# First attention: a unit's maxima spread by two matmuls with ones and copied into the scores' banks by ScalarE for the last five of nine key tiles

### What is the reference?

```python
xn = layer_norm(x, g1, b1)              # x: the context, 77 rows of a batch
ln_lat = layer_norm(latents, g2, b2)    # latents: layernorm(x), 1024 rows of a batch
q = ln_lat @ Wq                         # 16 heads of 64
k, v = split(concatenate([xn, ln_lat], axis=1) @ Wkv)
weight = einsum('bhld,bhnd->bhln', q * scale, k * scale)
weight = where(full_mask, weight, -max)
weight = softmax(weight, axis=-1)
out = einsum('bhln,bhnd->bhld', weight, v)
x = x + out @ Wout
```

### What does the change do?

At the head of each unit two new side jobs (`row`) multiply ones with the 64 rows of `qm` of one head each, into two side banks, and VectorE copies both to `mlaid` in SBUF (128 x 2 x 512): there every partition holds the negated maxima of all queries. For the key tiles 4 to 8 the scores leave out the pair with ones. In its place ScalarE, after the exponential of tile t, copies `mlaid` (128 x 1024) into the PSUM tile that the exponential has just read, and the matmuls of tile t + 2 add onto it (no `start`). TensorE waits for that copy (`laid`) where it waited for the exponential. The tiles 0 to 3 are as before.

```diff
--- before.py
+++ after.py
@@ -437,8 +437,11 @@
 
 
 
-SIDE = ("max", "cmax", "q", "k", "turn", "sum", "inv", "out")
-PAIRED = ("max", "cmax", "out")
+
+
+LAID = 4
+SIDE = ("max", "cmax", "q", "k", "turn", "sum", "inv", "out", "row")
+PAIRED = ("max", "cmax", "out", "row")
 
 
 def unit_order(j):
@@ -446,7 +449,8 @@
     s, v = [("s", t) for t in range(NKT)], [("v", t) for t in range(NKT)]
     k = [[("k", i)] if j % 2 == 0 else [] for i in range(3)]
     out = [("out", i) for i in range(4)]
-    first = [s[0], *m[0:2], s[1], *m[2:4], s[2], *m[4:6], *k[0], s[3], *m[6:8], s[4], *m[8:10], ("sum", 0), *v[0:4]]
+    row = [("row", i) for i in range(2)]
+    first = [*row, s[0], *m[0:2], s[1], *m[2:4], s[2], *m[4:6], *k[0], s[3], *m[6:8], s[4], *m[8:10], ("sum", 0), *v[0:4]]
     second = [("inv", 0), s[5], *m[10:12], s[6], *m[12:14], *k[1], s[7], *m[14:16], *v[4:7]]
     third = [("cmax", 0), ("cmax", 1), s[8], ("turn", 0), *out[0:2], *k[2], ("q", (j + 2) % UNITS), *out[2:4], *v[7:9]]
     return first + second + third
@@ -465,6 +469,7 @@
 
 
 
+    row_at = [first_job[j] + plan[j].index(("row", 1)) for j in range(UNITS)]
     sum_at = [first_job[j] + plan[j].index(("sum", 0)) for j in range(UNITS)]
     last_out = [max(first_job[j] + n for n, (kind, _) in enumerate(plan[j]) if kind == "out") for j in range(UNITS)]
     SPLITS = sum(kind in "qk" for kind, _ in flat)
@@ -498,6 +503,7 @@
         o_sum = al.sb("o_sum", [P, 2 * P])
         ones = al.sb("ones", [P, QUARTER])
         onesr = al.sb("onesr", [P, P], F32R)
+        mlaid = al.sb("mlaid", [P, 2, TB])
         mx = al.sb("mx", [P, 8, 3])
         negmax = al.sb("negmax", [P, 8])
         maxrow = al.sb("maxrow", [8, P], F32R)
@@ -524,6 +530,7 @@
         high_done = al.sem("high_done")
         negmax_done = al.sem("negmax_done")
         row_in = al.sem("row_in")
+        laid = al.sem("laid")
         sc_ready = al.sem("sc_ready")
         exp_done = al.sem("exp_done")
         pv_done = al.sem("pv_done")
@@ -655,6 +662,12 @@
                             nc.scalar.activation(dst, src, ACT.Exp).then_inc(exp_done, 1)
                         else:
                             nc.scalar.activation(dst, src, ACT.Exp, bias=mcol[0:C, j // 2:j // 2 + 1]).then_inc(exp_done, 1)
+                        if LAID <= t + 2 < NKT:
+
+                            if t + 2 == LAID:
+                                act.wait_ge(side_done, p * JOBS + (PRO + row_at[j] + 1))
+                            act.wait_ge(exp_done, g + 1 + 2)
+                            nc.scalar.activation(sc[(j * NKT + t) % 2][:, :, :], mlaid[:, :, :], ACT.Copy).then_inc(laid, 1)
 
                     for kind, i in orders[j]:
                         if kind == "s":
@@ -723,6 +736,8 @@
 
                         dve.wait_ge(row_in, units * 32)
                     nc.vector.tensor_copy(maxrow[:, :], bank[0:8, 0:P]).then_inc(side_done, 1)
+                elif kind == "row":
+                    nc.vector.tensor_copy(mlaid[:, i, :], bank[:, :]).then_inc(side_done, 1)
                 elif kind == "sum":
                     nc.vector.tensor_copy(o_sum[:, :], bank[:, 0:2 * P]).then_inc(side_done, 1)
                 elif kind == "inv":
@@ -806,6 +821,8 @@
                         last = pe.matmul(bank[:, tile * CP:(tile + 1) * CP],
                                          qh[unit % 2][rows, tile * P:(tile + 1) * P], kh[kslot][rows, S:S + CP],
                                          start=(tile == 0), stop=True, skip_group_check=True)
+                elif kind == "row":
+                    last = pe.matmul(bank[:, :], onesr[rows_of[i], :], qm[unit % 2][rows_of[i], :], start=True, stop=True)
                 elif kind == "turn":
                     pe.wait_ge(negmax_done, units)
                     last = pe.transpose(bank[0:8, 0:P], negmax[:, :], ident[:, :])
@@ -836,11 +853,14 @@
                 dst = sc[(j * NKT + t) % 2]
                 k_h, k_l, q_h, q_l, q_m = kh[j // 2], kl[j // 2], qh[j % 2], ql[j % 2], qm[j % 2]
                 keys = slice(t * P, t * P + rows)
-                terms = ((k_h, keys, q_h), (k_h, keys, q_l), (k_l, keys, q_h), (onesr, slice(0, rows), q_m))
+                terms = [(k_h, keys, q_h), (k_h, keys, q_l), (k_l, keys, q_h)]
+                if t < LAID:
+                    terms.append((onesr, slice(0, rows), q_m))
                 for m, (kk, cols, qq) in enumerate(terms):
                     for h in range(2):
                         last = pe.matmul(dst[0:rows, h, :], kk[rows_of[h], cols], qq[rows_of[h], :],
-                                         start=(m == 0), stop=(m == 3))
+                                         start=(m == 0 and t < LAID), stop=(m == len(terms) - 1),
+                                         skip_group_check=(t >= LAID))
                 last.then_inc(sc_ready, 1)
 
             def values(j, t):
@@ -873,7 +893,10 @@
                     def scores_of(t):
                         g = u * NKT + t
 
-                        pe.wait_ge(exp_done, g + 1)
+                        if t < LAID:
+                            pe.wait_ge(exp_done, g + 1)
+                        else:
+                            pe.wait_ge(laid, u * (NKT - LAID) + (t - LAID + 1))
                         scores(j, t)
 
 
@@ -891,6 +914,8 @@
                             unit = i
                             if j == 2:
                                 pe.wait_ge(wh_done, p + 2)
+                        elif kind == "row":
+                            unit = j
                         elif kind == "k":
                             unit = 2 * ((j // 2 + 1) % 2)
                             if j == 2:
```

### What did one profiled run look like?

How to read it: one execution, slowest core, us unless ns; L and a number is a source line. 1 busy time by engine, 2 the same in 40 slices (tenths; PEclk the granted TensorE clock), 3 DMA queues, 4 the chain that set the end, 5 groups by cost and what they waited for, 6 DMA issues and landing times. The chain is left out here.

```text
span 1562.8 us, 24542 instructions
## 1 busy us (share of the span) xinstructions
PE 1339.6 (86%) x8338; PEld 830.5 (53%) x8349; DVE 974.6 (62%) x1751; ACT 676.9 (43%) x897; POOL 710.0 (45%) x323
## 2 busy tenths in 40 slices
PE   6969999999999999999999999979996767579208
PEld 4745555555555555555555555547665555468108
DVE  5265565556656656555656556563886598565984
ACT  5224343444443444343444344335554433347753
POOL 3416667577576675666675676632001322100000
PEclk9979999999999999999999999989997788889659
DMA  5420000000000000000000000032002000000001
GB/s 200 177 58 1 16 15 0 15 15 0 15 15 0 15 15 15 0 16 6 11 15 15 0 15 0 0 107 75 1 1 94 1 1 1 1 1 0 0 1 55
DMA packets 38122, 38.49 MB, mean 25 GB/s; under 512 B 2606, under 2 KB 34714, under 8 KB 38068
## 3 DMA queue, kind: packets, MB, share of 16 engines
q1 hardware_dynamic: 38068, 37.75, 7.3%
HBM read 26.49 MB, written 11.12 MB: 24 GB/s over the span
## 5 line engine op out<-in xcount | busy, mean ns | idle before, releaser
L607 POOL TENSOR_TENSOR att_acc<-att_acc,att_probs 128x1024 f32<-128x1024 f32 (+1 forms) x224 | 531.2, 2371 | 86.9 <-ACT att_probs L655 46.7
L711 DVE TENSOR_REDUCE att_mx<-att_side 128x1 f32<-128x512 f32 x528 | 339.0, 686 | 88.2 <-PE att_side L801 87.1
L655 ACT ACTIVATE att_probs<-att_sc 128x1024 f32<-128x1024 f32 x256 | 261.8, 1025 | 227.9 <-PE att_sc L842 219.6
L850 PE MATMUL att_po<-att_probs,att_v 128*64 128x512 f32 (+1 forms) x1152 | 268.5, 601 | 0.0
L602 POOL TENSOR_TENSOR att_acc<-att_probs 128x1024 f32<-128x1024 f32 x32 | 76.6, 2394 | 245.1 <-ACT att_probs L655 245.1
L850 PEld LDWEIGHTS att_po<-att_probs,att_v 128*64 128x64 f32 (+1 forms) x1152 | 74.2, 136 | 143.1 <-issue 133.2
L737 DVE SCALAR_TENSOR_TENSOR res_x<-att_side,att_o_inv,res_x 128x256 f32<-128x256 f32 x264 | 115.6, 479 | 35.6 <-PE att_side L830 25.3
L842 PE MATMUL att_sc<-att_qh,att_kh 64*128 64x512 f32 (+1 forms) x576 | 126.5, 434 | 7.0 <-ACT att_probs L655 2.8
L801 PE MATMUL att_side<-att_kh,att_qh 64*128 64x512 f32 x528 | 123.6, 463 | 6.6 <-DVE att_mx L711 5.4
L842 PE MATMUL att_sc<-att_qm,att_onesr 64*128 64x512 f32 (+1 forms) x576 | 115.1, 392 | 0.6 <-issue 0.6
L842 PE MATMUL att_sc<-att_qh,att_kl 64*128 64x512 f32 (+1 forms) x576 | 115.5, 396 | 0.0
(11 more groups left out here) (314 smaller groups left out, 2444.8 us busy)
## 6 DMA issues: line engine op xcount, KB each, us to landing
v_scratch<-val_vs SPq DMA_DIRECT2D x16, 512.0 KB
att_v<-v_scratch SPq DMA_DIRECT2D x16, 512.0 KB
moe_raw<-w_upT SPq DMA_DIRECT2D x2, 1408.0 KB
res_x<-x SPq DMA_DIRECT2D x4, 512.0 KB, 6.7
moe_raw<-w_downT SPq DMA_DIRECT2D x2, 1024.0 KB, 6.4
out<-res_x SPq DMA_DIRECT2D x4, 512.0 KB, 2.9
att_qm<-att_maxrow SPq DMA_DIRECT2D x66, 2.0 KB
wv_raw<-L_xattn_Wkv SPq DMA_DIRECT2D x1, 1024.0 KB
```

What stands on the lines that cost most here:

```text
L607: nc.gpsimd.tensor_tensor(a[0:rows, :, :], a[0:rows, :, :], slot[0:rows, :, :], ALU.add).then_inc(acc_done, 1)
L655: nc.scalar.activation(dst, src, ACT.Exp).then_inc(exp_done, 1)
L711: nc.vector.tensor_reduce(mx[:, 4 * head + tile, half:half + 1], bank[:, :], AX.X, ALU.max).then_inc(side_done, 1)
L850: last = pe.matmul(po[rows_of[h], :], v[j // 2][0:rows, t, rows_of[h]], pr[0:rows, h, :], start=(t == 0), stop=(t == NKT - 1), skip_group_ ...
```

### How long did it take before?

| | before |
|---|---|
| median of 3 runs (lowest, highest) | 1553.0 us (1549.66, 1561.32) |
| profiled execution, its own time | 1564.55 us |
| profiled execution, span | 1562.8 us |
| mean granted TensorE clock | 0.938 of full speed |
| TensorE busy in the span | 1339.6 us (86%) |
| VectorE busy | 974.6 us (62%) |
| ScalarE busy | 676.9 us (43%) |
| GpSimd busy | 710.0 us (45%) |
| TensorE busy in 300 to 600 us | 290.92 of 300 us, granted clock 1.00 |
| TensorE busy in 600 to 900 us | 287.95 of 300 us, granted clock 0.99 |

### Did it help?

The kernel needs nearly the same time, 0.49% more.

| | before | after |
|---|---|---|
| median of 20 runs each (lowest, highest) | 1556.06 us (1547.52, 1563.93) | 1564.68 us (1558.78, 1567.88) |
| ratio after / before, 95% interval | | 1.0049 [1.0030, 1.0067] |
| profiled execution, span | 1562.8 us | 1557.2 us |
| TensorE busy | 1339.6 us | 1312.6 us |
| VectorE busy | 974.6 us | 1014.1 us |

The changed kernel is slower by half a per cent: by the ratio 7.6 us of 1556.06 (4.7 to 10.4), while the two medians lie 8.6 us apart. The two profiled spans stand the other way round, and can't be used whole: behind the first attention they differ by 11 us (537.8 and 526.9 us), in stages that the change doesn't touch, and a second execution of the changed kernel took 532.6 us there. So the comparison goes by the first attention alone, and there by its units.

What follows compares the result with a forecast made beforehand. The prediction took TensorE as full in the first attention, busy 288 to 291 of 300 us. Per unit +0.9 us (no k job) and +0.1 us (with one) gave 16 x 1.0 = 16 us more: 1568 us, range 1543 to 1590.

Steps and rivals of the forecast that it cites:

- the waits for ScalarE's copies: In the scores of the first attention: five copies a unit, put at 1.0 us each, between an exponential and tile t's scores.
- VectorE's two copies: At a unit's head: two copies of about 0.69 us ahead of ten maxima, delaying the sum of exponentials by 0.5 to 0.6 us.
- The case that had the highest chance: Whole kernel time: slower by over 1%, chance 0.50, against 0.36 for within 1% and 0.14 for faster by over 1%.
- What a pair with ones costs: On TensorE in the first attention: 0.24 us a pair, not 0.40; 0.96 us less a unit, 31 us if all counted.
- the tiles 5 to 7: In each unit's scores: only these tiles' savings count, 0.7 us; those of tiles 4 and 8 end as longer waits.
- Units without a k job: The 16 first-attention units in which TensorE makes no keys for later units: each 0.9 us longer.
- stall at tile 7: On TensorE, in units making no keys: tile 7's scores wait about 0.9 us for the exponential and then a copy.
- Units with a k job: The 16 units making keys: 1.6 us of other matmuls hide the stall, copies delay the job's ScalarE part; each +0.1 us.
- The way to the other side: First attention: copies start early and VectorE's slack absorbs its two, keeping 0.7 of 0.96 us: 22 us, 1531 us.

### Why was the prediction right, and where its terms were off?

**The direction and the time.** A loss of 16 us was forecast, to 1568 us, because the waits for ScalarE's copies and VectorE's two copies would eat all that TensorE saves. 1564.68 us was measured, a loss of 7.6 us by the ratio (4.7 to 10.4). The direction and the mechanism are right: TensorE is busy 27 us less in the whole span, and the first attention takes 11 us more (891.1 and 891.4 us, against 880.0; another execution of before took 885.3, with one unit of 36.1 us where its like took 30.7). The size was half of the forecast. The case that had the highest chance, 0.50 for slower by over 1%, did not come; the loss is 0.5%.

**The main cause.** Tile t's scores go into the PSUM tile that the exponential of tile t-2 reads. Before, they waited for that exponential; now ScalarE's copy of 1.03 us stands between. From the start of tile 5's exponential to the end of the copy for tile 7 it is 2.1 us, and TensorE, which has only the scores of tile 6 and their maxima to do in the meantime, stands idle 0.67 us before tile 7 in each of the 16 units without a k job (those at j = 1 and 3, in which TensorE makes no keys for later units). With tile 7 alone given back its pair with ones, those units fell from 27.07 to 26.47 us, and the attention from 891.1 to 885.0 us although each unit with a k job lost 0.23.

The account of the 32 units comes from kernels with one part each. The copies cost the 16 units without a k job 0.80 us each (from -0.25 us with the pairs merely left out to +0.55 us with the copies in their place), 12.8 us, and the others 0.1 us or less. The head, which is two matmuls with ones and two VectorE copies, costs about 0.34 us in 24 units and 0 to 0.1 in the 8 at j = 0, 8 to 9 us. The shorter scores give back 0.25 us in 16 units and 0.46 in 16, 11.4 us. That leaves some 10 to 11 us of loss, as measured in the attention. The waits for the copies are the largest term; by these figures the head alone, with the shorter scores, would have left a gain of 2 to 3 us.

**What a pair with ones costs.** 0.24 us by the distance of the starts: right, and the 0.40 us of its record would have been wrong. That most of it wouldn't count was right too. With the five pairs left out and nothing in their place, the attention was 11 us shorter, of the 37 us that 5 x 0.23 x 32 makes. Tile 4's saving ends before the sum of the exponentials, which waits for VectorE's maxima; tile 8's in the wait for the negated maxima, which went from 0.2 to 0.4 us; tile 6's, and without a k job tile 7's, in the wait for one of the three side banks that VectorE has to free. The prediction let the tiles 5 to 7 count, 0.7 us: one pair too many with a k job, two too many without.

**VectorE's two copies.** They were to push the sum back by 0.5 to 0.6 us. The sum of a unit without a k job did come 0.55 us later, but for other reasons: with the head alone it was 0.35 us, of which 0.25 is the matmul pair itself and only 0.10 VectorE, and with the copies alone it was 0.20 us, from tile 4's wait of 0.55 us for its copy, which the prediction hadn't seen. A right total of two wrong terms.

**Units without a k job.** +0.9 us was forecast and +0.91 measured. The hit is in good part luck. The terms that the prediction names were 0.9 us of stall at tile 7 and 0.5 to 0.6 of VectorE's delay, against 0.7 saved. That is 0.7 to 0.8, or about 1.0 with the pair of matmuls that the head adds; the sum is not written out. Measured were 0.80 for the copies (0.60 of it at tile 7, the rest at tile 4) and 0.34 for the head, against 0.25 saved, 0.89. The costs were put 0.3 us or more too high and the saving 0.45, and these errors nearly cancel.

**Units with a k job.** +0.1 us was forecast, since the copies would hold back ScalarE's part of the k job; measured -0.09 us (j = 2) and -0.38 (j = 0). Here a term was mis-sized. That part does come later (VectorE's waits for it, 18 in 500 us, went from 22.6 to 30.4 us together), but TensorE has values and other side jobs to do and shows no wait for it. And the head of a unit at j = 0 costs 0 to 0.1 us instead of 0.34, as TensorE already waited 0.47 us there for the first exponential. By the units the loss is 16 x 0.91 - 8 x 0.09 - 8 x 0.38 = 10.8 us, just above the measured interval, where the prediction had 16. What takes off the last 3 us in whole times was not shown; before's own long unit, 5.4 us more in one of its two traces, is a candidate.

**The way to the other side** needed 0.7 us of saving kept in every unit and no stall: 22 us. Even with head and copies both left out, the attention gained only 11.

### What carries over to other kernels?

When work is moved from a full engine to one with half its time free, look at the one dependence it is put into and not at the shares. ScalarE was busy 43% of the span; copies of 1 us, each between an exponential and the next use of its PSUM tile, still made a unit 0.80 us longer where the five matmul pairs that they replaced gave back 0.25 us. They cost next to nothing in units where TensorE had a long job in between. Ask of every matmul saved which wait comes next behind it; here three to four of five savings became longer waits for VectorE. Where units repeat, compare their lengths by kind: two spans of the same kernel before differed by 10.5 us, more than the effect.

### What did the runs show of the hardware?

**A copy into PSUM costs an exponential's time.** SBUF to PSUM, 128 x 1024, took 1.03 us against 1.02 us for the exponential from PSUM to SBUF (means of 160 and 256 in the changed kernel), and the copy into the PSUM tile that the exponential before had just read started 0.04 us behind its end, even with the wait in between. The Trainium skill, page "ScalarE: Activation LUTs", section "Step-by-step: what each stage is for", says that an ACTIVATE is faster when it writes to PSUM than when it writes to SBUF; at this size no difference is seen, though the two instructions differ in their source and function too, so no run here puts that to the test by itself.

**The length of TensorE's loop.** With the head's matmuls and all nine pairs with ones kept, TensorE's loop body of four units is longer than before's by 8 matmuls and 8 weight loads. There TensorE stood idle 1.9 to 2.8 us at the head of four of seven rounds. The whole kernel moved 63 packets on the queue of instructions, where before moved 36 in one execution and 27 in another, and the changed kernel, whose body has 64 such instructions fewer than before's, 27. The packets' times tie the two together. From 220 to 1000 us no packet moved on that queue in the executions without a long unit, and nine moved in each round with one: 27 + 9 is 36, and 27 + 4 x 9 is 63. The queue in before's first trace from 670 to 785 us, the round with the long unit, and with the head alone from 335 to 455 us, the first of its four:

```profile
q8 instruction: 9, 0.15, 0.6%
```

```profile
q8 instruction: 9, 0.15, 0.5%
```

So a long unit is the head of a round whose instructions are fetched again. The queue is not divided by engine; that they are TensorE's is inferred from its idle time, and why it hits some rounds and not others is open. The Trainium skill, page "Runtime: NRT & Kernel Launch", section "Instruction fetch mechanics", says that instructions come in blocks of 16 KiB and that a taken branch out of the present window waits for a fetch; the packets' size agrees (0.44 MB in 27, 1.03 MB in 63), as does the place of the idle time, at the head of a round.

**The clock after such a gap.** In before's long unit, TensorE idled for 2.43 us until 680.36; granted clock by stretches (columns: us, busy time of TensorE, its weight loads, VectorE, ScalarE, GpSimd, then the clock):

```profile
680.00:682.00 2.00, 1.64 (x12) 1.45 (x14) 0.00 (x0) 0.38 (x1) 0.00 (x0) 0.85 0.77 226
682.00:689.00 7.00, 6.36 (x26) 4.16 (x24) 3.87 (x6) 2.69 (x3) 2.81 (x2) 0.55 0.00 0
689.00:700.00 11.00, 10.73 (x70) 5.39 (x69) 5.55 (x10) 4.50 (x5) 7.46 (x4) 1.00 0.01 1
```

The granted clock was 0.55, near its lower level of 1.2 GHz, for some 7 us, from about 1 us behind the idle time on; otherwise it was 1.00, the upper level, from 119 us to the end of the attention. The unit lost 5.4 us, more than twice the gap. Of this, 0.64 us is a second idle stretch at 684.33.
